# A feed-forward layer in split f32: the row products placed one by one among the seven products of a pair

## What was changed

Pairs for which `among_rows` holds (all but the last pair of a batch, and the first of the first batch) take a new order on TensorE: three row steps of tile t-2 stand among the six steps of each of the first four products, two row steps of tile t-1 among those of the next two, six more row steps follow, and the last two stand in the fourth product. On ScalarE the high part of tile t+2 is split before the Gelu of tile t, the seeding copy of a batch's first and last pair stands behind the Gelu of the tile before, ahead of that tile's split (in the other pairs it comes behind the split, as before), and the squares and a table scaling stand earlier. On VectorE the low parts of tiles t+1 and t+2 stand before and behind the upper right addition, both ahead of the lower right one, and the steps left over from the former batch's rows come ahead of the low part of the hidden tile t+1.

```diff
+        def among_rows(b, t):
+            return not (is_first(b) and t == RING) and t + 2 in pair_tiles(b)
+        def seeded_ahead(b, t):
+            if t not in pair_tiles(b) or is_first(b) and t == RING:
+                return False
+            return t == LAG or not among_rows(b, t)
...
+            def product_step(bank, weights_of, x_of, onto, i):
+                k, part = divmod(i, 3)
+                (w_hi, w_lo), (x_hi, x_lo) = weights_of(k), x_of(k)
+                weights, moving = ((w_hi, x_hi), (w_hi, x_lo), (w_lo, x_hi))[part]
+                return pe.matmul(h_bank[:, bank, 0:HALF], weights, moving, start=not onto and i == 0,
+                                 stop=onto or i == STEPS - 1, skip_group_check=onto)
             def product(bank, weights_of, x_of, onto=True):
 
-                out_half = h_bank[:, bank, 0:HALF]
-                for k in range(KC // 2):
-                    (w_hi, w_lo), (x_hi, x_lo) = weights_of(k), x_of(k)
-                    pe.matmul(out_half, w_hi, x_hi, start=not onto and k == 0, stop=onto, skip_group_check=onto)
-                    pe.matmul(out_half, w_hi, x_lo, start=False, stop=onto, skip_group_check=onto)
-                    mm = pe.matmul(out_half, w_lo, x_hi, start=False, stop=onto or k == KC // 2 - 1,
-                                   skip_group_check=onto)
+                for i in range(STEPS):
+                    mm = product_step(bank, weights_of, x_of, onto, i)
+                return mm
+            def row_step(b, t, i, first=False):
+                s, part = divmod(i, 3)
+                (w_hi, w_lo), (h_hi, h_lo) = splits(b, t)
+                cols = slice(s * P, (s + 1) * P)
+                hidden_part, w_part = ((h_hi, w_hi), (h_hi, w_lo), (h_lo, w_hi))[part]
+                if first and not is_first(b) and part == 0:
+                    pe.wait_ge(rows_taken, SB * (b - 1) + s + 1)
+                mm = pe.matmul(row_bank[:, s, :], hidden_part[:, cols], w_part[:, WI:],
+                               start=first and part == 0, stop=False)
+                if i == 3 * SB - 1:
+                    mm.then_inc(tile_used, 1)
+            def product_among_rows(bank, weights_of, x_of, onto, b, t, row_steps, first=False):
+                for i in range(STEPS):
+                    if i % (STEPS // len(row_steps)) == 0:
+                        row_step(b, t, row_steps[i // (STEPS // len(row_steps))], first)
+                    mm = product_step(bank, weights_of, x_of, onto, i)
                 return mm
 
...
+            def pair_among_rows(b, t, first):
+                n = nth(b, t)
+                pe.wait_ge(h_split, TILES * b + t - 1)
+                pe.wait_ge(w_split, TILES * b + t + 1)
+                pe.wait_ge(hidden_ready, TILES * b + t - 1)
+                product_among_rows(upper(t), weights_in(b, t, 0), x_part(0, 0), False,
+                                   b, t - LAG, (0, 1, 2), first).then_inc(first_summed, 1)
+                pe.wait_ge(t_split, 2 * b + 1)
+                pe.wait_ge(s_split, n)
+                product_among_rows(SIDE, weights_summed(1), x_summed(1), False,
+                                   b, t - LAG, (3, 4, 5), first).then_inc(fifth_summed, 1)
+                pe.wait_ge(seeded, n)
+                product_among_rows(upper(t), weights_in(b, t, 1), x_part(1, 0), True,
+                                   b, t - LAG, (6, 7, 8), first).then_inc(hidden_summed, 1)
+                product_among_rows(LOWER, weights_summed(2), x_summed(2), True,
+                                   b, t - LAG, (9, 10, 11), first).then_inc(sixth_summed, 1)
+                pe.wait_ge(h_split, TILES * b + t)
+                pe.wait_ge(fifth_copied, n)
+                product_among_rows(SIDE, weights_summed(4), x_part(1, 1), True,
+                                   b, t - 1, (0, 1)).then_inc(third_summed, 1)
+                pe.wait_ge(partial_copied, n)
+                pe.wait_ge(t_split, 2 * b + 2)
+                product_among_rows(LOWER, weights_summed(3), x_summed(3), True,
+                                   b, t - 1, (2, 3)).then_inc(seventh_summed, 1)
+                for i in range(4, 10):
+                    row_step(b, t - 1, i)
+                pe.wait_ge(w_split, TILES * b + t + 2)
+                pe.wait_ge(lower_right_ready, n)
+                product_among_rows(LOWER, weights_in(b, t + 1, 1), x_summed(4), True,
+                                   b, t - 1, (10, 11)).then_inc(hidden_summed, 1)
...
                 for t in pair_tiles(b):
+                    if among_rows(b, t):
+                        pair_among_rows(b, t, t == LAG)
+                        continue
                     six_products(b, t)
...
-            def activate(b, e, t):
-                _, (high, _) = splits(b, t)
+            def gelu(b, e, t):
                 slot = t % RING
                 act.wait_ge(hidden_summed, TILES * b + t + 1)
                 if in_pair(b, t) and t % 2 == 0:
                     act.wait_ge(upper_right_ready, nth(b, t))
                 act.activation(hidden[:, slot, :], h_bank[:, sum_bank(b, t), :], ACT.Gelu,
                                bias=bias[:, bass.ds(TILES * e + t, 1)]).then_inc(hidden_ready, 1)
+            def high_h(b, t):
+                _, (high, _) = splits(b, t)
                 act.wait_ge(hidden_ready, TILES * b + t + 1)
-                act.copy(high, hidden[:, slot, :]).then_inc(h_high_ready, 1)
+                act.copy(high, hidden[:, t % RING, :]).then_inc(h_high_ready, 1)
+            def activate(b, e, t):
+                gelu(b, e, t)
+                high_h(b, t)
+            def seed_lower(b, t):
+                act.wait_ge(hidden_ready, TILES * b + t)
+                act.wait_ge(first_summed, nth(b, t))
+                act.copy(h_bank[:, LOWER, 0:HALF], h_bank[:, upper(t), 0:HALF]).then_inc(seeded, 1)
...
             def pair(b, e, t, former, last):
                 n = nth(b, t)
-                act.wait_ge(first_summed, n)
-                act.copy(h_bank[:, LOWER, 0:HALF], h_bank[:, upper(t), 0:HALF]).then_inc(seeded, 1)
+                if not seeded_ahead(b, t):
+                    seed_lower(b, t)
                 act.wait_ge(fifth_summed, n)
                 act.copy(fifth[:], h_bank[:, SIDE, 0:HALF]).then_inc(fifth_copied, 1)
                 if is_first(b) and t == 2 * RING:
                     sines()
+                squared = former is not None and t in (LAG, RING)
+                if squared:
+                    if t == LAG:
+                        act.wait_ge(mean_ready, b)
+                    square_rows(former, t - LAG)
+                    square_rows(former, t - 1)
+                if not last and t == TILES - RING:
+                    scale_tables(b, (cosines,))
                 act.wait_ge(sixth_summed, n)
                 act.copy(partial[:], h_bank[:, LOWER, 0:HALF]).then_inc(partial_copied, 1)
                 high_ahead(b, t + 1)
+                if among_rows(b, t):
+                    high_ahead(b, t + LAG)
                 activate(b, e, t)
 
                 early = is_first(b) and t == RING
@@ -571,18 +667,14 @@
                     high_ahead(b, t + LAG)
                 if t + 2 in pair_tiles(b):
                     high_s(b, t + 2)
-                squared = former is not None and t in (LAG, RING)
-                if squared:
-                    if t == LAG:
-                        act.wait_ge(mean_ready, b)
-                    square_rows(former, t - LAG)
-                if not last and t >= TILES - RING:
-                    scale_tables(b, (cosines if t == TILES - RING else sines_,))
-                if not early:
+                if not last and t == TILES - LAG:
+                    scale_tables(b, (sines_,))
+                if not early and not among_rows(b, t):
                     high_ahead(b, t + LAG)
-                activate(b, e, t + 1)
-                if squared:
-                    square_rows(former, t - 1)
+                gelu(b, e, t + 1)
+                if seeded_ahead(b, t + 2):
+                    seed_lower(b, t + 2)
+                high_h(b, t + 1)
...
+                if last:
+                    late = {**late, 8: ((scale_rows, 2), (rotate_rows, 2)), 10: ()}
                 for t in pair_tiles(b):
                     following = (b, t + 2) if t + 2 in pair_tiles(b) else None if last else (b + 1, LAG)
                     if following and t + 2 < TILES:
                         sum_weights(*following)
-                    upper_right(b, t)
-                    low_w(b, t + 1)
+                    if among_rows(b, t):
+                        low_w(b, t + 1)
+                        upper_right(b, t)
+                        low_w(b, t + LAG)
+                    else:
+                        upper_right(b, t)
+                        low_w(b, t + 1)
                     lower_right(b, t)
                     low_h(b, t)
                     early = is_first(b) and t == RING
```

(17 more changed lines are left out.)

## The computation

```python
# x: (8, 512, 512); one expert per batch: Wi (512, 2048), Wo (2048, 512)
h = gelu(einsum('bsh,bhi->bsi', x, Wi[e]) + bi[e])
o = einsum('bsi,bih->bsh', h, Wo[e]) + bo[e]
r = o + x
y = (r - mean(r)) * rsqrt(var(r) + 1e-12) * gamma[e] + beta[e]
out = y with its columns, four by four, rotated by theta[b] and phi[b]
```

## Where the time went without the edit

| | before |
|---|---|
| median of 3 runs | 703.27 us |
| profiled execution: its time, its span | 700.8 us, 699.1 us |
| TensorE matmul busy | 686.3 us (98%), 4037 matmuls |
| VectorE busy | 580.2 us (83%) |
| ScalarE busy | 465.3 us (67%) |
| TensorE's share of the chain that ended last | 91% |
| granted TensorE clock | 0.998 |

### Profiler output for the unedited kernel

How to read it: one execution, slowest core, us unless ns; L and a number is a source line. 1 busy time by engine, 2 the same in 40 slices (tenths; PEclk the granted TensorE clock), 3 DMA queues, 4 the chain that set the end, 5 groups by cost and what they waited for, 6 DMA issues and landing times.

```text
span 699.1 us, 12585 instructions
## 1 busy us (share of the span) xinstructions
PE 686.3 (98%) x4037; PEld 605.7 (87%) x4037; DVE 580.2 (83%) x973; ACT 465.3 (67%) x752; POOL 78.2 (11%) x132
## 2 busy tenths in 40 slices
PE   8999999999999999999999999999999999999996
PEld 5889888998898988998889988889888899889874
DVE  5877598887988879888898888988889888888667
ACT  6776867658666677656777567675677666776561
POOL 0100003200040000400014000130001300013002
PEclk9999999999999999999999999999999999999999
DMA  7853245624457344573436535464344743356301
GB/s 227 291 152 118 91 150 212 172 101 147 146 191 179 102 139 149 200 190 105 137 131 205 173 105 173 146 173 159 129 165 168 161 151 105 116 191 174 108 31 60
DMA packets 37001, 105.23 MB, mean 151 GB/s; under 512 B 4082, under 2 KB 6258, under 8 KB 35954
## 3 DMA queue, kind: packets, MB, share of 16 engines
q1 hardware_dynamic: 32082, 96.03, 39.8%
q0 software_dynamic: 4608, 8.39, 7.7%
q10 hardware_dynamic: 288, 0.52, 0.2%
HBM read 96.54 MB, written 8.39 MB: 150 GB/s over the span
## 4 chain that ended last, share of the span: by engine, by line
PE 91%; ACT 2%; DVE 2%; issue 1%; DMA 1%; SPq 1%; POOL 1%; POOLq 0%; ACTq 0%; DVEq 0%
PE row_bank L326 16%; PE row_bank L327 16%; PE row_bank L328 16%; PE h_bank L347 13%; PE h_bank L348 12%; PE h_bank L349 12%; PE h_bank L326 3%; PE h_bank L328 2%; PE h_bank L327 2%; ACT hidden L524 1%; DMA w_raw<-weights_dram 1%; DVE result L797 1%; DVE w_low L698 1%; ACT squares L553 0%; DVE rows L768 0%
## 5 line engine op out<-in xcount | busy, mean ns | idle before, releaser
L326 PE MATMUL row_bank<-w_high,h_high 128*128 128x512 f32 x504 | 197.3, 392 | 0.0
L327 PE MATMUL row_bank<-w_low,h_high 128*128 128x512 f32 x504 | 197.2, 391 | 0.0
L328 PE MATMUL row_bank<-w_high,h_low 128*128 128x512 f32 x504 | 196.1, 389 | 0.0
L698 DVE TENSOR_TENSOR w_low<-w_raw,w_high 128x1024 fp32r<-128x1024 f32 x122 | 135.0, 1107 | 33.3 <-ACT w_high L516 32.5
L516 ACT CAST w_high<-w_raw 128x1024 fp32r<-128x1024 f32 x122 | 116.6, 956 | 12.6 <-PE row_bank L328 12.5
L524 ACT ACTIVATE hidden<-h_bank,bias 128x512 f32<-128x512 f32 x128 | 87.8, 686 | 40.9 <-DVE h_bank L754 22.9
L328 PEld LDWEIGHTS row_bank<-w_high,h_low 128*128 128x128 f32 x504 | 94.7, 188 | 20.5
L326 PEld LDWEIGHTS row_bank<-w_high,h_high 128*128 128x128 f32 x504 | 94.9, 188 | 16.6
L327 PEld LDWEIGHTS row_bank<-w_low,h_high 128*128 128x128 f32 x504 | 94.9, 188 | 15.7
L704 DVE TENSOR_TENSOR h_low<-hidden,h_high 128x512 fp32r<-128x512 f32 x126 | 87.0, 691 | 19.9 <-ACT h_high L527 19.3
L347 PE MATMUL h_bank<-t_high,s_high 128*128 128x256 f32 x318 | 90.9, 286 | 0.5 <-DVE s_low L724 0.2
(11 more groups left out here) (126 smaller groups left out, 1250.9 us busy)
## 6 DMA issues: line engine op xcount, KB each, us to landing
w_raw<-weights_dram SPq DMA_DIRECT2D x124, 512.0 KB, 3.3
x_residual<-x_rows_dram SPq DMA_DIRECT2D x8, 1024.0 KB, 5.3
x_residual<-params_dram POOLq DMA_DIRECT2D x32, 256.0 KB, 6.8
out_dram<-result SPq DMA_DIRECT2D x32, 256.0 KB, 3.9
x_raw<-xT_dram SPq DMA_DIRECT2D x30, 256.0 KB, 4.1
param<-params_dram SPq DMA_DIRECT2D x8, 512.0 KB, 6.0
w_raw<-weights_dram SPq DMA_DIRECT2D x7, 256.0 KB, 5.0
x_raw<-xT_dram ACTq DMA_DIRECT2D x2, 256.0 KB, 3.4
```

Of the source, the lines that this page charges most:

```text
L326: pe.matmul(bank, s_high, m_high, start=first, stop=False)
L327: pe.matmul(bank, s_high, m_low, start=False, stop=False)
L328: return pe.matmul(bank, s_low, m_high, start=False, stop=last)
L698: dve.tensor_tensor(low[:, part], w_raw[:, t % RING, part], as_f32(high[:, part]), ALU.subtract).then_inc(w_split, 1)
```

## A guess before measuring

The prediction took TensorE to bound the kernel (busy 98% of the span, 91% of the chain of waits). It summed 703.3 + 19.4 (fourth product's wait) - 2.6 (seeding copy) to about 720 us, range 705 to 733.

## Measured

The edit cost 4.9% of the run time.

The kernel takes 736.11 us after the change (median; 735.48 to 738.74) against 702.79 us before: a ratio of 1.0489 (95% interval 1.0467 to 1.0512), 33 us slower. The profiled execution has a span of 737.0 us against 699.1 us. The number of matmuls (4037) is as before, and the mean granted clock nearly so (0.996 against 0.998); the work of VectorE (574 us) and ScalarE (470 us) hardly moved either. The waits are new. The page after: busy time, and the chain that ended last by engine.

What follows compares the result with a forecast made beforehand.

Steps and rivals of the forecast that it cites:

- Slower, by VectorE's chain ahead of the fourth product: Fourth product waits for VectorE's lower right addition, queued behind tile t+2's subtraction; slower by over 0.3%, chance 0.83.
- The size of that wait: Fourth product can start at 4.16 us against TensorE's 3.72, 0.44 us late; in 44 pairs 19.4 us.
- No other new wait: In the forecast's sum, the only wait added was the one ahead of the fourth product, 19.4 us.
- Mixing long and short steps saves nothing: TensorE's product and row steps: same number, weights loaded one step ahead in either order, so mixing takes nothing off.
- the faster rival: Alternating steps hide 0.01 us per product step and VectorE meets the fourth product: 18 us go, 684 us; faster, chance 0.12.
- The seeding copy: TensorE's waits for the seeding copy can go, taking off 2.6 us in all.
- The tail: The end of the kernel hardly moves; no time was added or taken off for it.

## Review

### Why the prediction had the direction right and the time too low

Main cause of the measured 33 us: TensorE's new order begins the next pair right behind the fourth product, 4.9 us after the sixth product and no longer 7.6 us (both counted without waits), and in that time VectorE, which works through its queue in order, cannot finish what the pair needs, in the order in which the change gave it. The change made a pair last 11.10 us in place of 10.49, in 44 pairs 26.8 us, and made TensorE wait 1.65 us at the start of seven batches. With three moves in VectorE's queue alone (both additions ahead of the weights' subtraction that stood before them, and the low part of hidden tile 0 ahead of two row sums), and the change otherwise kept, the kernel took 704.94 us beside 702.28 before. Why such a queue is felt: by the Trainium skill, page "TensorE: Matmul & The Clock Gate", section "Architectural detail: the array is 16× 32×32, not 1× 128×128", ScalarE and VectorE take their instructions strictly in order. The trace agrees: with the change, the low part of hidden tile 0 had its input at 374.86 and started at 376.54, behind two row sums that nobody was waiting for yet.

Point by point:

- **Slower, by VectorE's chain ahead of the fourth product: right.** The prediction had the fourth product wait for the lower right addition behind tile t+2's weights, in 44 pairs. The trace shows just these 44 waits, and moving the addition ahead of the weights removed them all.
- **The size of that wait: too small.** The term was 0.44 us a pair (19.4 us); measured were 0.61 us (26.8 us). From the sixth product's end the chain took 4.25 us in place of 4.16: VectorE's four instructions took the 2.76 us forecast, but the handovers, put at 0.09 us together, took 0.18, of which 0.15 us lie between VectorE's last instruction and TensorE's next; TensorE's own way to the fourth product was 3.73 us, as forecast (3.72). That makes a wait of 0.52 us. The remaining 0.08 us or so is a cost left out: the first matmul after a wait holds up the next by 0.31 us and not by 0.23.
- **No other new wait: wrong, and the largest miss.** The prediction's sum carried a single new wait, the one ahead of the fourth product. The pair now also begins with row steps, ahead of which TensorE waits for the low part of a hidden tile. At a batch's start that part stood behind two row sums of the former batch: 1.65 us in each of seven batches, 11.6 us, the larger part of the 16 us by which the forecast of 720 fell short (the undersized wait gave another 7.4 us, and the seeding copy took 1.1 us off). With it put ahead of them the kernel took 725.61 us, 10 us less. The row order before hid this queue behind six products; the prediction looked at what the wait for the fourth product had become, and not at every wait whose place in TensorE's order had moved forward.
- **A second loop, hidden by the first: not foreseen by the prediction, nor by the expectation of the run that moved the lower right addition alone.** With that move, which took the fourth product's wait away, the kernel took 727.12 us where 710 was expected, since the low part of hidden tile t, by way of split, Gelu and upper right addition, held the pair at 10.81 us, and a wait for the low part of the weight sums in each batch's last pair grew from 0.2 to 5.5 us in all. Only with the upper right addition first as well did a pair come down to 10.65 us.
- **Mixing long and short steps saves nothing: right.** In the kernel with two of the moves (lower right addition, low part of hidden tile 0), the row steps put together ahead of each product made it 716.08 us against 715.76, so the faster rival, in which the mixture hid 0.01 us of each product step, did not come about. (Its price was also added up loosely: 703.3 - 2.6 - 18.5 is 682, not 684.)
- **The seeding copy: right in direction.** The prediction gave it 2.6 us from the view of waits; from start to start it was 3.7 us.
- **The tail: right.** From the last matmul to the end it is 7.0 us before (692.1 to 699.1) and after (730.0 to 737.0).

So the direction and the mechanism of one wait were right, but the time (720, range to 733) was too low by one wait left out and one sized too small. Open: what makes the last 0.4% with the three moves. The loss there, 0.16 us a pair, is seen only in the six batches that the program runs as a loop, and no run shortened VectorE's instructions or wrote the loop out. Also untried is a later wait: the program waits for the low part ahead of a pair's first row step, though only the third reads it, and for the lower right addition ahead of a row step that does not read it.

### What to carry to other kernels

When the bounding engine's steps are rearranged, list every wait whose place moves forward and find for each the last instruction behind it and all that stands ahead of this one in its engine's queue, at the start of an outer iteration too. Then work out each loop's length per iteration and take the longest; removing one wait brings back only the difference to the next loop (here 11.10, then 10.81, then 10.65 us against 10.49 of work). Where another engine works close behind, put first in its queue what is waited for first: three such moves were worth 31 us here. The step order that they were to serve gained nothing: with them it was still 0.4% slower than the old one.

### What the runs showed of the hardware

A wait costs TensorE more than the view of waits tells: a gap of 0.52 us was listed as 0.35, and the first 512-column matmul after it holds the next up for 0.31 us in place of 0.23. From the end of VectorE's instruction to the matmul that it releases it took 0.15 us ahead of the fourth product, in all 44 pairs. At the border of two pairs the same instruction, released by the same one, started 0.24 us behind in the six batches of the loop and 0.05 to 0.06 us behind in the two that are written out; at a batch's start it was 0.35 us in the loop and 0.06 us in the last batch. VectorE's starts stand some 0.08 us closer than its recorded durations (0.87 us behind a subtraction of 0.95 us).

Waits can cost clock too. In the run with TensorE's new order and the old order of the splits, TensorE waited some 2 us in nearly every pair. In seven places the granted clock fell within 1.5 us behind such a wait to 0.50, a level of 1.2 GHz, and a 256-column step took 0.21 us and a 512-column one 0.43 us; most waits of that length were followed by no such stretch.

At full clock a 256-column step took 0.117 to 0.12 us and a 512-column step 0.227 to 0.235 us on average, in every mixture. By the Trainium skill, page "TensorE: Matmul & The Clock Gate", section "Back-to-back issue gap", the isolated gap at full clock is, in ns, the number of columns over 2.4 plus 2.5, which gives an estimate of 0.109 and 0.216 us. The steps here are some 0.01 us longer at either size. The shorter sustained spacing of 131 ns that the section gives for 512 columns was not seen with the split f32 (fp32r) matmuls of this kernel.
